# Nine spare products before the first turn, spare products around the first own keys, and a new place for the low bias rows

### What is the reference?

```python
Q = x_normed @ W_q.T                              # own 128 tokens x 256
scores = coef * einsum('bsd,bnd->bsn', Q, ctx)    # each token against the 128 context rows of its batch
thr = top_k(scores, 54)[..., -1:]                 # keep the 54 largest of 128
att = softmax(where(scores < thr, -inf, scores))
x = x + einsum('bsn,bnd->bsd', att, ctx) @ W_o.T
...
h = gelu(x_normed @ w1 + b1)                      # first experts: the bias b1, 1280 columns
```

### What was edited?

The spare products at the start go from six to nine. `bias_rows` is split: the products of the high halves stay ahead of the queries, those of the low halves come behind them. Behind those stand four new spare products, and one more stands between the two halves of the first own keys.

```diff
-WARM_START = 6
+WARM_START, WARM_CONTEXT = 9, [4, 1]
...
-            def own_products(dst, weights, moving, steps, ready=()):
+            def own_products(dst, weights, moving, steps, ready=(), spins=0):
...
                 for k in range(steps):
                     if k:
+                        stay_busy(spins)
                         for signal in ready:
                             pe.wait_ge(*signal)
...
-            def bias_rows():
+            def bias_highs():
 
                 pe.wait_ge(ones_ready, 1)
-                for halves, row in ((b1_hi, b1_h), (b1_lo, b1_l)):
-                    for i, (bank, c) in enumerate(B1_BANKS):
-                        pe.wait_ge(halves, i + 1)
-                        last = pe.matmul(ps[:, bank, 0:c.stop - c.start], ones_r[:, :], row[:, c], start=row is b1_h, stop=row is b1_l)
-                        if row is b1_l:
-                            last.then_inc(b1_ps, 1)
+                for i, (bank, c) in enumerate(B1_BANKS):
+                    pe.wait_ge(b1_hi, i + 1)
+                    pe.matmul(ps[:, bank, 0:c.stop - c.start], ones_r[:, :], b1_h[:, c], start=True, stop=False)
+
+            def bias_lows():
+
+                for i, (bank, c) in enumerate(B1_BANKS):
+                    pe.wait_ge(b1_lo, i + 1)
+                    pe.matmul(ps[:, bank, 0:c.stop - c.start], ones_r[:, :], b1_l[:, c], start=False, stop=True).then_inc(b1_ps, 1)
 
             def attend0():
                 pe.wait_ge(spare_ready, 1)
                 stay_busy(WARM_START)
                 pe.wait_ge(ld_ident, 16)
                 turn(0)
-                bias_rows()
+                bias_highs()
                 pe.wait_ge(ld_a0, 16)
...
                     last.then_inc(q_ps[e], 1)
+                bias_lows()
+                stay_busy(WARM_CONTEXT[0])
                 pe.wait_ge(ld_ct[0], 16)
                 pe.wait_ge(qd_ready[0], 1)
-                own_keys(3, ready=[(ld_ct[1], 16), (qd_ready[1], 1)]).then_inc(sc_ps, 1)
+                own_keys(3, ready=[(ld_ct[1], 16), (qd_ready[1], 1)], spins=WARM_CONTEXT[1]).then_inc(sc_ps, 1)
```

More of the change, by code:

```diff
@@ L556, in own_products, with own_keys @@
                 return last
-            def own_keys(bank, ready=()):
+            def own_keys(bank, ready=(), spins=0):
                 return own_products(lambda rows: ps[rows, bank, 0:P], lambda k, c: qd[:, k, c],
-                                    lambda k, b: ct[:, k, keys(b)], K, ready)
+                                    lambda k, b: ct[:, k, keys(b)], K, ready, spins)
             def own_context(bank, width):
```

### What did one profiled run look like?

The page is one execution under the profiler, slowest core; times in us unless marked ns, Lnnn a source line. Parts: engine busy times, 40 slices in busy tenths (PEclk is TensorE's granted clock), DMA queues, the critical chain, the costliest instruction groups (busy, mean ns, idle before and its releaser), DMA issues.

```text
span 164.1 us, 2942 instructions; the slowest of 8 cores (163.0 to 164.2 us)
## 1 busy us (share of the span) xinstructions
PE 156.1 (95%) x1066; PEld 124.9 (76%) x1066; DVE 107.5 (66%) x288; ACT 90.9 (55%) x169; POOL 25.9 (16%) x31
## 2 busy tenths in 40 slices
PE   7899989999998989999999999999999999999993
PEld 6674447678887879989966887888889976778992
DVE  4538964645678946858955789898648947465501
ACT  5225353488976857579686194858469432202420
POOL 2601204120139971000010100000000010110000
PEclk9999999999999999999999999999999999999999
DMA  5899999973795500039992029999999561000000
GB/s 75 221 353 330 318 321 340 312 276 121 215 313 170 206 0 4 0 104 296 278 303 81 0 58 324 270 306 351 313 337 384 161 196 59 6 0 0 0 0 32
DMA packets 9573, 30.48 MB, mean 186 GB/s; under 512 B 1484, under 2 KB 3543, under 8 KB 8024
## 3 DMA queue, kind: packets, MB, share of 16 engines
q1 hardware_dynamic: 9414, 30.30, 58.1%
q10 hardware_dynamic: 146, 0.01, 0.1%
HBM read 30.17 MB, written 0.13 MB: 185 GB/s over the span
## 4 chain that ended last, share of the span: by engine, by line
PE 75%; DVE 12%; DMA 5%; issue 2%; ACT 2%; SPq 1%; POOL 0%; DVEq 0%; ACTq 0%
PE ps L680 21%; PE ps L696 18%; PE ps L542 6%; DMA ct<-ctx_t 5%; PE ps L688 5%; PE ps L554 3%; PE ps L799 3%; PE ps L781 3%; PE ps L519 2%; PE ps L595 2%; PE ps L744 2%; PE ps L526 1%; PE ps L809 1%; DVE minus_means L1196 1%; DVE work L1188 1%
## 5 line engine op out<-in xcount | busy, mean ns | idle before, releaser
L904 ACT ACTIVATE high_ring<-up_ring 128x1024 fp32r<-128x1024 f32 (+5 forms) x36 | 30.1, 886 | 7.1 <-DMA up_ring<-w_in 7.1
L696 PE MATMUL ps<-down_ring,ht 128*128 128x256 f32 (+1 forms) x138 | 32.9, 380 | 0.0
L1283 DVE TENSOR_TENSOR low_ring<-up_ring,high_ring 128x1024 fp32r<-128x1024 f32 (+4 forms) x30 | 28.7, 995 | 0.0
L680 PE MATMUL ps<-high_ring,xt_h 128*128 128x512 f32 (+5 forms) x72 | 27.3, 384 | 0.0
L696 PEld LDWEIGHTS ps<-down_ring,ht 128*128 128x128 f32 (+1 forms) x138 | 24.7, 190 | 3.1 <-issue 0.3
L680 PE MATMUL ps<-low_ring,xt_h 128*128 128x512 f32 (+5 forms) x72 | 25.2, 356 | 0.0
L680 PE MATMUL ps<-high_ring,xt_l 128*128 128x512 f32 (+5 forms) x72 | 19.8, 356 | 0.0
L481 POOL TENSOR_TENSOR rstd<-var_eps,mhalf 128x1 f32<-128x1 f32 x8 | 4.7, 590 | 93.9 <-DVE var_eps L1146 82.7
L990 ACT ACTIVATE s_act<-ps,rstd 128x512 f32<-128x512 f32 (+5 forms) x18 | 10.8, 601 | 13.4 <-PE ps L680 13.2
L680 PEld LDWEIGHTS ps<-high_ring,xt_h 128*128 128x128 f32 x72 | 13.6, 189 | 1.7
L680 PEld LDWEIGHTS ps<-low_ring,xt_h 128*128 128x128 f32 x72 | 13.6, 189 | 1.7
(11 more groups left out here) (219 smaller groups left out, 232.6 us busy)
## 6 DMA issues: line engine op xcount, KB each, us to landing
up_ring<-w_in SPq DMA_DIRECT2D x11, 1024.0 KB, 9.7
down_ring<-w_in SPq DMA_DIRECT2D x12, 512.0 KB, 9.4
down_ring<-w_in SPq DMA_DIRECT2D x4, 384.0 KB, 7.4
up_ring<-w_in SPq DMA_DIRECT2D x2, 768.0 KB, 13.0
ct<-ctx_t SPq DMA_DIRECT2D x2, 512.0 KB, 8.2
cn<-ctx_n SPq DMA_DIRECT2D x1, 1024.0 KB, 12.9
up_ring<-w_in SPq DMA_DIRECT2D x2, 512.0 KB, 12.8
rest_w<-rest_in SPq DMA_DIRECT2D x1, 1024.0 KB, 14.8
```

Source lines behind the costliest of these rows:

```text
L680: last = pe.matmul(dst, src[:, k, :], half(g, a, a + group.width), start=p == 0, stop=p == len(parts) - 1)
L696: last = pe.matmul(ps[:, Y_BANK, 0:D], ht[0:size, g % 2, a:a + P], down_ring[0:size, slot, c * D:(c + 1) * D], start=first and c == 0, sto ...
L904: return act.activation(dst, src, ACT.Copy)
L1283: last = dve.tensor_tensor(low_halves(g, a, b), weights(g, a, b), highs(g, a, b).bitcast(F32), ALU.subtract)
```

### How fast was the old version?

| | before |
|---|---|
| median of 3 runs | 167.07 us (166.79 to 167.18) |
| profiled execution, its own time | 166.22 us |
| its span on the slowest core | 164.2 us |
| spans of all cores | 163.0 to 164.2 us |
| TensorE busy | 156.1 us (95%) |
| VectorE busy | 107.5 us (66%) |
| ScalarE busy | 90.9 us (55%) |
| HBM traffic | 30.3 MB, 185 GB/s over the span |

### What happened to the run time?

Run time went up by 1.3%.

The kernel became slower: 168.84 us as the median of 6 runs (168.5 to 170.09) against 167.12 us of the kernel before (6 runs), a ratio of 1.0133 with a 95% interval of 1.0097 to 1.0170.

The account below looks back on a forecast made before the run. Up to about 12 us the first attention was taken to bound the kernel, VectorE's sort awaiting TensorE's scores; 0.55 us from earlier own keys plus perhaps a tenth from late key products: 167.07 - 0.65 = 166.4 us, range 165.8 to 167.05.

Parts of the forecast that it names:

- closing the idle gap: Core 4's 0.67 us idle before the first turn: nine spare products close it, fast rate expected from there on.
- The price of the other side: Extra start products only delay, clock falls awaiting context, own keys no earlier, start 0.3 us later: about 167.4 us; slower 0.10.
- the second half of the own keys would end about 0.55 us earlier: First attention, core 4: context lands at 11.12 us, then fast-rate keys end near 11.67 instead of 12.21 us.
- a shift of the scores reaches the end: VectorE's sort follows the own keys at once, so their gain of about 0.55 us should reach the kernel's end.

### Why was the prediction wrong?

The main cause: **the spare products around the first own keys run at half rate on the cores whose TensorE has not gone over to the fast rate, and there they stand on the path to the scores.** On such a core of the changed kernel four of them take 2.0 us ahead of the own keys, with the context already there, and the fifth 0.4 to 0.5 us between the two halves, where the rise came. With these five taken out and all else of the change kept, the kernel took 1.0022 (0.9988 to 1.0056) of the time before instead of 1.0133; with the five kept and the start back at six spare products it took 1.0140 (1.0074 to 1.0207); with only the low bias rows moved, 1.0007 (0.9972 to 1.0042).

- **The step that failed: closing the idle gap would bring the fast rate from the first turn on.** The gap did close: TensorE has no idle time on the two slow cores from 1.05 us on. But they stayed at the slow rate until about 13.9 us, and the queries took 2.08 us there as before. What stood between, as far as the runs show, was the bias products, which contract over one row. With these made 128 rows long by zeros, all eight cores of two profiles (sixteen of sixteen) formed their queries fast, in 1.05 to 1.16 us, and the kernel with all its spare products was not slower than the one before (0.9896, 0.9813 to 0.9979, over three executions). With one-row bias products behind nine spare products, two profiles had 12 of 16 cores fast; if each core missed with that chance of a quarter, sixteen without a miss would come, by estimate, once in a hundred times. With the nine starting products themselves cut to one row, of the same duration, none of eight cores was fast before its own keys, and the ratio rose to 1.0166 (1.0048 to 1.0285). So at equal busy time the rise came or stayed out with the products that TensorE ran.
- **The three extra products may have raised the odds.** Behind six starting products, mostly with an idle gap after them, 11 of 24 cores of three profiles were fast in the high bias rows; behind nine it was the 12 of 16. With counts so small that is not shown, and better odds that still leave one core of eight behind do not help a time that the slowest core sets.
- **Which core loses changes from execution to execution.** Cores 1 and 4 of the changed kernel ran the same rows to 6.04 us, and one rose and the other did not. The Trainium skill, in "TensorE: Matmul & The Clock Gate" under "What's actually happening", says that the window by which the clock is set runs freely and does not begin with the kernel, so that the moment of the rise varies; the two cores agree. The same section ties the clock to how busy the engine has been of late; the run with one-row starting products, at equal busy time with no core risen before its own keys, shows that for such products this is not the whole of it. I argued from one core, but the metric is the slowest of eight: each of the six executions had one or two late cores.
- **The price of the other side was mis-sized.** I saw that the clock might stay down and put that at 0.3 us, for the later start alone. The four spare products at the slow rate (2.0 us) and the fifth (0.5 us on core 4) were left out of that sum; the own keys ended 2.8 us later there, at 14.99 instead of 12.21 us.
- **Right that a core which rises can gain, wrong in what bounds it.** I held that the second half of the own keys would end about 0.55 us earlier, the context's landing being the bound. On the five cores that rose early and stayed so the scores were scaled at 10.8 to 11.8 us, against 12.4 us on the slowest core before, and these cores ended at 162.4 to 164.0 us. But on four of these five the spare products were the bound: on core 1 both halves of the context had landed by 9.5 us, and the second half started at 10.92 us, behind the fifth spare product. And a core need not gain: core 6, fast in the high bias rows of both kernels, had its scores at 11.27 us before and at 11.73 us after.
- **Right: a shift of the scores reaches the end.** On core 4 the scores came 2.8 us later (15.16 instead of 12.38 us), and its span grew by 2.5 us, from 164.2 to 166.7 us.

What stays open: one core of the changed kernel fell back to half rate at 9 us (granted clock 0.50 from 9 to 12 us) and ended at 165.2 us. In the two profiles with bias products of 128 rows no core of sixteen fell back before the end of its own keys, though one sat idle for 1.95 us among them; no run sets apart which products kept it up. Nor was that kernel run without the spare products around the own keys, so whether these gain anything once every core rises is not shown.

### What carries over to other kernels?

Spare products that are to hold the clock up must be priced at the slow rate on the slowest core, since a core that has missed its rise pays for them in full on its critical path. Before adding any, look at what TensorE does ahead of the rise on every core: here closing an idle gap left 4 of 16 cores behind, and filling the rows of the thin products as well left none of sixteen. And read the rate from durations of one form on each core, early and late, rather than from the mean clock.

### What did the runs show of the hardware?

- Nine starting products over one row of the contraction (4.20 us) left all eight cores at the slow rate until their own keys. Nine over 128 rows, of the same columns and duration, left sixteen of sixteen cores fast by their queries where the bias products too had 128 rows, and six of eight in each of two profiles where the bias products had one row.
- The record of the granted clock says 1.000 also for a core that has not yet risen: core 4 of the changed kernel shows 1.000 over its whole span, with 2.08 us for eight query products that take 1.16 us on core 1. The Trainium skill's "TensorE: Matmul & The Clock Gate", under "Seeing it yourself", warns that the clock events of a trace cannot be trusted fully; this trace agrees.
